# The window mask of local attention: added by VectorE instead of by matrix products

## What was changed

The mask stays in SBUF as fp32. The score products write PSUM alone. VectorE adds the mask to the scores on the way from PSUM to SBUF, takes the maximum from SBUF, and adds the negated maximum in SBUF in a third pass. The exponential waits for that third pass instead of for the emptied slot.

```diff
                 def exponentials(n):
-                    act.wait_ge(*read("S", n))
+                    act.wait_ge(centred_ready, n + 1)
                     nc.scalar.activation(prob[:, n % 2], prob[:, n % 2], ACT.Exp, scale=8.0 * SS_SCALE).then_inc(exp_ready, 1)
...
                 def soft(n):
                     dve.wait_ge(filled["S"], n + 1)
-                    nc.vector.tensor_reduce(nm[:, n % 2], by_rc(unit("S", n)), AX.X, ALU.max, negate=True).then_inc(nm_ready, 1)
-                    dve.wait_ge(nm_ready, n + 1)
                     if n >= 2:
                         dve.wait_ge(filled["PT"], n - 1)
                         dve.wait_ge(rs_ready, n - 1)
                     nc.vector.tensor_tensor(prob[:, n % 2].rearrange("p c r k -> p r c k"), by_rc(unit("S", n)),
-                                            nm[:, n % 2, :, :, None].broadcast_to([P, 2, NC, 2 * WIN]), ALU.add).then_inc(drained[slot("S", n)], 1)
+                                            c.mask[:, int(n % QT == 0), None, None, :].broadcast_to([P, 2, NC, 2 * WIN]),
+                                            ALU.add).then_inc(drained[slot("S", n)], 1)
+                    dve.wait_ge(*read("S", n))
+                    nc.vector.tensor_reduce(nm[:, n % 2], prob[:, n % 2], AX.X, ALU.max, negate=True).then_inc(nm_ready, 1)
+                    dve.wait_ge(nm_ready, n + 1)
+                    nc.vector.tensor_tensor(prob[:, n % 2], prob[:, n % 2], nm[:, n % 2, :, :, None].broadcast_to([P, NC, 2, 2 * WIN]),
+                                            ALU.add).then_inc(centred_ready, 1)
...
                     elif kind == "S":
-                        first_tile = int(n % QT == 0)
-                        for j in range(WPT):
-                            rows = first_tile if j == 0 else 0
-                            for r in range(2):
-                                half = slice(64 * r, 64 * r + 64)
-                                nc.tensor.matmul(ps[32 * j:32 * j + 32, r * GT:(r + 1) * GT], c.identb[half, 64 * r:64 * r + WIN],
-                                                 c.mask[half, rows, None, :].broadcast_to([64, NC, 2 * WIN]),
-                                                 start=True, stop=False, skip_group_check=True)
                         pe.wait_ge(*read("qT", n))
                         pe.wait_ge(*read("kT", n))
...
-                                        start=False, stop=(ch == NC - 1), skip_group_check=True)
+                                        start=True, stop=True)
```

More of the change, by code:

```diff
@@ L103, in first_attention @@
         x_loaded, w_loaded, const_loaded = sem("x_loaded"), sem("w_loaded"), sem("p_const_loaded")
-        cleared, cast_ready, wT_filled, wT_ready = sem("p_cleared"), sem("cast_ready"), sem("wT_filled"), sem("wT_ready")
+        cleared, wT_filled, wT_ready = sem("p_cleared"), sem("wT_filled"), sem("wT_ready")
         filled = {kind: sem(f"p_{kind}_filled") for kind in SIDE_KINDS}
@@ L236, in _ @@
                 act.dma_start(win[:], wqkv.rearrange("(a p) m -> p a m", p=P)).then_inc(w_loaded, 16)
-                act.dma_start(c.mask32[:], c.mask_dram).then_inc(w_loaded, 16)
+                act.dma_start(c.mask[:], c.mask_dram).then_inc(w_loaded, 16)
                 nc.scalar.preload_act_table_set(LN_EXP)
@@ L365, in outputs @@
                                             den[:, t % 2, :, None].broadcast_to([P, H1, D1]), ALU.mult).then_inc(o_ready, 1)
-                dve.wait_ge(w_loaded, 80)
-                nc.vector.tensor_copy(c.identb[:], c.ident[:]).then_inc(cast_ready, 1)
-                nc.vector.tensor_copy(c.mask[:], c.mask32[:]).then_inc(cast_ready, 1)
                 centre(0, 0)
@@ L382, in _ @@
                             centre(int(kind[4]), g)
-                dve.wait_ge(cast_ready, 2)
             @block.tensor
@@ L580, in layers @@
         prob = sb("l_prob", [P, 2, NC, 2, 2 * WIN])
-        nm, rs = sb("nmax_l", [P, 2, 2, NC]), sb("rsum", [P, 2, NC, 2])
+        nm, rs = sb("nmax_l", [P, 2, NC, 2]), sb("rsum", [P, 2, NC, 2])
         pT = sb("pT", [P, NC, P])
@@ L585, in layers @@
         gl, hh = sb("gelu", [P, 2, GT]), sb("hidden", [P, len(FCH), GT])
+        centred_ready = sem("scores_centred")
         kT_cleared, v_cleared = sem("kT_cleared"), sem("v_cleared")
@@ L1103, in __init__ @@
         self.ident_dram, self.rope_dram, self.mask_dram = ident, rope, mask
-        self.ident, self.identb = sb("ident", [P, P]), sb("identb", [P, P], BF16)
+        self.ident = sb("ident", [P, P])
         self.ones_d, self.eps = sb("ones_d", [P, P]), sb("eps", [P, 1])
-        self.mask32, self.mask = sb("mask32", [P, 2, 2 * WIN]), sb("mask", [P, 2, 2 * WIN], BF16)
+        self.mask = sb("mask", [P, 2, 2 * WIN])
         self.rope = sb("rope", [P, QT, 4, DH])
@@ L1140, in constants @@
     ordinary = np.where((j > i) | (i > j + WIN), f(NEG), f(0))
-    start = np.where(j < 0, f(NEG), ordinary)
+    start = np.where((np.arange(P)[:, None] < WIN) & (j < 0), f(NEG), ordinary)
     return np.eye(P, dtype=f), tab, np.ascontiguousarray(np.stack([ordinary, start], 1)).astype(f)
```

## The program it belongs to

```python
for i in range(DEPTH):                       # DEPTH = 6
    x = attn_layer(shift_tokens(x), Wqkv[i], q_scale[i], k_scale[i], Wo[i]) + x
    x = ffn_layer(shift_tokens(x), ln_g[i], ln_b[i], W1[i], b1[i], W2[i], b2[i]) + x

# in attn_layer: q, k = l2norm(.) * scale, then rotary; then for each window of w = 32
mask = (it < jb) | (it > jb + w) | (jb == -1)
sim = jnp.einsum('bhwie,bhwje->bhwij', bq, bk2) * QK_SCALE      # bk2, bv2: 64 keys
sim = jnp.where(mask, -jnp.finfo(sim.dtype).max, sim)
attn = jax.nn.softmax(sim, -1)
out = jnp.einsum('bhwij,bhwje->bhwie', attn, bv2)
```

## The kernel as it stood

| | |
|---|---|
| time, median of 3 runs | 1831.44 us (1829.8 to 1835.4) |
| time of the profiled execution | 1833.4 us |
| its span in the profile | 1831.6 us |
| TensorE products busy | 1689.8 us (92%), 30124 |
| VectorE busy | 1377.3 us (75%), 1486 |
| ScalarE busy | 1041.1 us (57%), 1357 |
| GpSimd busy | 1134.5 us (62%), 578 |
| from 300 to 1700 us: TensorE, VectorE, GpSimd busy | 1356.92, 1118.64 and 896.01 us |
| granted TensorE clock from 300 to 1700 us | 0.99 |

### Profiler output for the unedited kernel

One profiled execution on the slowest core, in us unless ns is written; L12 is line 12 of the kernel. 1 busy time (PEld: TensorE's weight loads), 2 busy tenths in 40 slices (PEclk: granted clock), 3 DMA queues, 4 the chain that ended last, 5 costly groups with the idle time before them and its releaser, 6 DMA issues. The chain is left out here.

```text
span 1831.6 us, 67475 instructions
## 1 busy us (share of the span) xinstructions
PE 1689.8 (92%) x30124; PEld 1045.9 (57%) x30124; DVE 1377.3 (75%) x1486; ACT 1041.1 (57%) x1357; POOL 1134.5 (62%) x578
## 2 busy tenths in 40 slices
PE   6774899999999998999999999999999999999986
PEld 4551465656555665666656565565656665666552
DVE  2972897787777877778868778778787887887832
ACT  2223565567556556556657656566756765665643
POOL 4763987565656666567656667656675665665611
PEclk9996899999999999999999999999999999999988
DMA  5000122122222112221213222213221221221210
GB/s 149 1 1 0 38 71 54 37 54 85 66 54 54 48 44 89 65 52 50 55 49 88 65 56 54 54 37 90 66 65 37 55 54 48 65 70 40 54 37 23
DMA packets 75892, 99.55 MB, mean 54 GB/s; under 512 B 22486, under 2 KB 35540, under 8 KB 75476
## 3 DMA queue, kind: packets, MB, share of 16 engines
q1 hardware_dynamic: 74916, 94.91, 19.0%
q10 hardware_dynamic: 688, 0.33, 0.1%
HBM read 18.64 MB, written 1.05 MB: 11 GB/s over the span
## 5 line engine op out<-in xcount | busy, mean ns | idle before, releaser
L674 POOL TENSOR_TENSOR rot<-rot 128x1024 f32<-128x1024 f32 x192 | 453.1, 2371 | 279.9 <-DVE rot L829 279.8
L680 POOL TENSOR_TENSOR rot<-rot,rsqrt 128x1024 f32<-128x1024 f32 x192 | 363.8, 1916 | 262.1 <-ACT rsqrt L725 262.1
L941 PE MATMUL ring<-w_qkv,xsA 128*128 128x512 f32 x768 | 373.2, 610 | 4.5 <-PEq L154 4.5
L716 ACT ACTIVATE squares<-ring 128x1024 f32<-128x1024 f32 x192 | 197.1, 1027 | 195.9 <-PE ring L941 195.5
L826 DVE TENSOR_TENSOR rot<-ring,rope_layer 128x1024 f32<-128x1024 f32 x192 | 234.7, 1222 | 90.2 <-ACT squares L716 77.6
L829 DVE TENSOR_TENSOR rot<-ring,rope_layer 128x1024 f32<-128x1024 f32 x192 | 233.0, 1214 | 0.0
L844 DVE TENSOR_REDUCE nmax_l<-ring 128x16 f32<-128x1024 f32 x96 | 117.2, 1220 | 154.0 <-PE ring L970 154.0
L837 DVE TENSOR_REDUCE ss<-squares 128x16 f32<-128x1024 f32 x192 | 220.4, 1189 | 0.2 <-issue 0.2
L955 PE MATMUL ring<-ident,rot 128*128 128x128 f32 x1536 | 208.6, 280 | 12.7 <-POOL rot L680 7.2
L988 PEld LDWEIGHTS ring<-pT,v_win 64*64 64x64 f32 x9216 | 194.2, 138 | 45.1 <-issue 45.1
L988 PE MATMUL ring<-pT,v_win 64*64 64x32 f32 x9216 | 206.2, 223 | 13.2 <-issue 13.2
(11 more groups left out here) (122 smaller groups left out, 2429.5 us busy)
## 6 DMA issues: line engine op xcount, KB each, us to landing
v_win<-v_tok SPq DMA_DIRECT2D x384, 128.0 KB, 2.4
v_win<-v_tok SPq DMA_DIRECT2D x384, 64.0 KB, 2.1
w_qkv<-in_L_ffn_Wqkv SPq DMA_DIRECT2D x18, 512.0 KB, 6.5
w_o<-in_L_ffn_Wo SPq DMA_DIRECT2D x24, 128.0 KB, 3.4
w<-in_L_ffn_W SPq DMA_DIRECT2D x6, 341.0 KB
xin<-in_L_attn_x SPq DMA_DIRECT2D x4, 256.0 KB, 4.6
rope<-in_rope SPq DMA_DIRECT2D x1, 1024.0 KB, 7.1
out<-e_rows SPq DMA_DIRECT2D x4, 256.0 KB, 2.3
```

What stands on the lines that cost most here:

```text
L674: nc.gpsimd.tensor_tensor(rot[:, x, n % 2, :], rot[:, x, n % 2, :], rot2[:, x, :], ALU.add).then_inc(rot_ready[x], 1)
L680: nc.gpsimd.tensor_tensor(hv, hv, yv[:, x * HEADS:(x + 1) * HEADS, None].broadcast_to([P, HEADS, DH]), ALU.mult).then_inc(unit_ready[x], 1)
L716: nc.scalar.activation(sqr[:, x, :], unit("qk"[x], n), ACT.Square).then_inc(sq_ready[x], 1)
L941: m = nc.tensor.matmul(ps[:, h * GT:(h + 1) * GT], c.xsA[:, tile_col(n):tile_col(n) + P], wt.qkv[:, layer % 2, f:f + GT], start=True, stop ...
```

## Timing with the edit

Change in run time: +1.8%.

The changed kernel took 1867.42 us (1864.85 to 1869.41, 4 runs), the kernel before 1833.42 us in the same comparison: a ratio of 1.0184, with a 95% interval of 1.0157 to 1.0211, or 34 us more.

The account below looks back on a forecast made before the run. TensorE was taken to set the pace (97% busy, VectorE 80%). Stalls of 60 to 84 us less 25 us of mask products gave plus 35 to 60; plus 35 was taken: 1866 us, between 1822 and 1912.

Parts of the forecast that it names:

- 0.3 to 1 us of waiting: Third softmax pass on VectorE: held up by GpSimd's scaling of q and k, making 1.5 to 2.2 us per tile.
- the step with the output projection: Step of 20.5 us in each group of four tiles, said to hide all of VectorE's extra work.
- the steps with little TensorE work: Steps with the mean (13.5 us) and y products (14.2 us): TensorE was to stall 1 to 1.7 us.
- the step of the hidden products: Step of 17 us in each group of four tiles: gates were to come about 0.3 us later.
- the late q and k slots: Ring slots of q and k, said to come free late because VectorE would need about 15 us, so TensorE stalls.
- the lower half: Eight mask products removed per tile: 0.22 to 0.41 us each tile, 21 to 39 us in all, taken as 25 us.
- 60 to 84 us of stalls by a late VectorE: TensorE stalls of 2.5 to 3.5 us per group of four tiles, over 24 groups.
- the slack of the slots: Ring slots were said to give some slack, so plus 35 us was taken from plus 35 to 60.
- The way to the other side: Ring and 137 us idle before the maximum absorb the extra pass; removed products show fully: 1805 us; chance of faster 0.2.

## Afterwards

### Why the prediction was right, and the step of it that failed

**The time and the sign.** 1866 us was predicted with a range of 1822 to 1912, and 1867.4 was measured. The direction and the mechanism of the loss were right, but that the number fits within 2 us is luck: two terms of the sum were too large by about the same, and they offset each other (below, under the sum).

**The main cause of the 34 us** is the third VectorE pass, the subtraction of the maximum from SBUF to SBUF, because it and GpSimd's scaling of q and k hold each other up. With that pass replaced by another of the same size that never waits (1.21 us), the kernel took 1832.0 us beside 1829.4 of the kernel before, a ratio of 1.0015 (0.9995 to 1.0035), where the change had 1.0184. Most of the loss went although VectorE still had three passes, so it isn't VectorE's load alone. Both engines are held: whichever of the two begins first runs on. In 21 of the 24 tiles just ahead of the step with mean and variance it was VectorE's pass that waited, and leaving it out in these alone gave back 21 us of the 34. The prediction read this from an operation with two SBUF operands that took 0.69 us alone and 0.98 on average, and estimated 0.3 to 1 us of waiting; it was 0.69 us on average, 1.91 less 1.22, and 1.26 us in most tiles ahead of the step that matters. The Trainium skill, SBUF — State Buffer, "Who interferes with whom", says that a tensor_tensor with both inputs in SBUF contends with GpSimd's reads, and that tensor_reduce never does on trn2. The traces agree: the subtraction took up to 2.93 us, and the maxima from SBUF never over 1.22.

**Where it costs.** The prediction said that VectorE's lateness is hidden in the step with the output projection and shows in the steps with little TensorE work, 1 to 1.7 us each with the mean and with the y products, and 0.3 us in the step of the hidden products. The first two parts hold for the projection (+0.04 us) and for the mean (+1.12 us, 1.33 at its best), but the y step lost only 0.20 us and the h step 0.06. (Each difference is net of the 0.20 us that the missing mask products save.) Nearly all of the loss lies in one step of four. With the third pass left out only for the 24 tiles just ahead of that step, the kernel gained 21 us (1841.5 us, 1.0068); left out for 24 others, none (1865.9 us, 1.0201). The prediction named the late q and k slots as the way by which TensorE stalls. That is the smaller of two: v waited 0.3 us for k's slot, but the variance product waited 0.7 to 1.1 us for ScalarE's square of the centred values, and VectorE centres only after four rotations and a sum.

**The step that failed** is the gain of 25 us from the removed mask products ("I take the lower half, 25 us"). The time that they take was read a little high: it is 0.20 us per tile, 19 us in all. But taking them out, with VectorE as before, gave 1826.1 us beside 1829.8, a ratio of 0.9993 (0.9973 to 1.0013): nothing that can be measured, and clearly not 19 us. The score products are 128 short ones in 1.4 us, and TensorE stops in the middle of some of them, where the trace shows no other cause, until 1.2 to 1.6 us after a block of instructions has landed. Without the mask products these stops grew from 1.40 to 2.09 us per group of four tiles, or 17 of the 19 us, in one traced execution of each; the trace's own row of waits grew by 11 us (31.8 to 42.8). So the stops account for most of the missing gain. Why they grow isn't shown: the products come closer together without the mask products, and the blocks also end at other products. The Trainium skill, Runtime: NRT & Kernel Launch, "Instruction fetch mechanics", says that instructions are fetched in blocks of 16 KiB and that the cost of crossing a block is mostly hidden. The blocks have that size here, and mostly they are hidden: the changed kernel had 232 of them and 22 stops over 0.7 us in the score products. But of the 26 blocks that landed while a score unit ran, 20 landed in a stop.

**The sum.** Predicted were 60 to 84 us of stalls by a late VectorE, less 25 us of products, and of the resulting 35 to 60 us the lowest was taken for the slack of the slots. Between whole kernels the added pass cost 35 us (1.0184 against 0.9993 with the products left out alone), and the products gave nothing: both terms were 25 us or more too large. The stalls were oversized at the y step above all. It was given 1 to 1.7 us like the step with the mean, but the prediction's own figures make it 0.4 to 1.1 us (13.1 us of VectorE work and 1.5 to 2.2 more, against a step of 14.2), and 0.8 to 1.5 for the mean (12.8 us of work against 13.5). Added up over TensorE's work on a group of four tiles, there were 0.8 us less of undisturbed time and 2.3 us more of waiting, which is 1.5 us (1.4 by the steps). Of the 2.3 us, 1.1 are the two waits around the variance product (v for its slot, the product for the square) and 0.5 the stops inside the score products.

**The way to the other side** was that the idle time of VectorE absorbs the extra pass and the products show in full, 1805 us. Its first half is nearly true for a pass that doesn't wait for GpSimd (1832.0 us, 1.0015); its second half is not (1826.1 us with the products left out, where 19 us less would be 1811).

**What stays open.** With all three passes and the mask products kept, the kernel took 1847.4 us (1.0094, 1.0057 to 1.0132), 16 us less than the change by the ratios and 20 by the medians, though the products cost their 0.20 us and the third pass took nearly as long (1.77 us on average against 1.91). The stops inside the score products were 0.73 us per group there against 1.93, which is 29 us in all, partly given back by longer stops among the products of O (21.5 us against 19.7 in all). TensorE was also at half clock (1.2 GHz) for 10 us of the stretch from 260 to 1700 us against 27, which is worth half of the difference, by estimate some 8 us. A single filler product of the same length in their place didn't bring it (1861.4 us, stops of 1.62 us), so the length of the gap isn't enough.

The traces settle one part. The kernel before and the one with three passes and the mask products give TensorE the same list of products, and the stops of the second, 14 in number, stand at 14 of the 21 places of the first; so here the list can't be what shortened the stops from 1.40 to 0.73 us, and only the softmax passes differed. How a later VectorE lets the blocks land in time, and why it doesn't in the changed kernel, wasn't tried. With the mask products kept, then, three passes in place of two cost 17 us, and without them 35.

### What to carry to other kernels

Before moving work to a second engine, look at where its operands lie: a pass from SBUF with two SBUF operands beside a busy GpSimd cost 1.9 us here, the same pass with PSUM as its source 1.2. Price it in the step that has least work on the pacing engine, and follow the whole queue of the late engine to its last consumer there, not only to the buffers that it frees. If both orders of two colliding passes occur, look at which one is first in the step that matters. And try by itself what the removed work gives back: here 19 us of mask products gave nothing measurable, while the stops for instructions grew by 11 to 17 us.

### What the runs showed of the hardware that was not expected

- TensorE waited for its own instructions, as far as landings and stops tell. In the changed kernel the 22 stops of over 0.7 us inside the score products had a median of 2.0 us from one product to the next, and 20 of them held the landing of an instruction block; in the kernel with the products out it was 22 of 23, in the kernel before 14 of 21, where the stops are shorter. Over all eight kernels, each of the 170 stops ended 1.2 to 1.6 us after a landing, and kernels with the same list of TensorE products stop at the same products.
- Longer stops are followed by half clock now and then. In the kernel before, each of the six stretches at half clock in the layers (3.4 or 6.8 us each, 31 us together) began 2 to 4 us after the start of a stop of 1.9 to 3.2 us; one stop began at 569.4 us and the clock was at half from 573.3. But of the 17 stops over 1.5 us from one product to the next, 10 weren't followed by it within 6 us. In the changed kernel it was 27 us.
- GpSimd is held back as well as holding. The scaling that takes 1.90 us (median) took up to 2.94 us in the changed kernel, and at most 2.39 before. The 23 that took over 2.5 us all began 0.04 to 0.05 us after the start of a third VectorE pass, which itself took 1.22 us:

```profile
L677 POOL TENSOR_TENSOR rot<-rot,rsqrt x192: 1898/1904/2942, 194.2 to 1782.9; 128x1024 f32<-128x1024 f32 x192
```
